# Experts' results in three pairs of PSUM banks with the routing between the gates' halves, and attention's norm and v on ScalarE

## The chip, the cores and the metric

The kernel runs on one core of a Trainium2 chip. The metric is the device time of one launch in microseconds (us); the time before is the median of three runs, 1665.43 us (1664.6 to 1670.61).

## The reference

Input x is 16 batches of 512 tokens of 128 channels. It goes through two layers, each of the form `x = x + attention_like(LN(x)) + feed_forward(LN(x))`.

- Layer 0: causal attention with 16 heads of 8 channels and position slopes, and a feed-forward 128 to 512 to 128 with ternary weights and relu.
- Layer 1: four S4D blocks one after the other (layer norm, long convolution done through a transform, gelu, a 128 to 256 product, a gated half, residual), and a mixture of experts: router logits over 8 experts, softmax, and per token the best expert's 128x128 product times its probability.

```python
xn = _layernorm(x)
x = x + L0_attn(xn) + L0_ffn(xn)
xn = _layernorm(x)
x = x + L1_attn(xn) + L1_ffn(xn)
# L1_ffn: gate = max(softmax(xt @ router_w + router_b)); idx = argmax
#         y = gate * (xt @ expert_w[idx] + expert_b[idx])
```

## The kernel before

Each engine has its own instruction stream, written out by hand as Python classes with the same method names (`slot`, `step`, `turn`), and every hand-over is a semaphore wait on a count. Nothing reorders: the order of the calls is the order of each engine.

**Stage one, `conv_and_attention` (about 0 to 885 us).** `begin` builds the tables of the S4D kernels and takes batches 0 and 1 into their first steps. Then `drive` runs 17 slots, one a batch. In a slot the four groups of heads g = 0 to 3 run interleaved: maxima of the scores (`fill`, VectorE L968 and L962), the exponentials (`tile`, ScalarE L686, one `tile_ps` pair of banks that TensorE may write again only when the exponential before has read it), the causal mask (GpSimd L537), the product with v (`pv`), and small jobs that all go through one bank, `misc_ps`, one after the other. `unit_steps` writes the order: at g = 3, step 1 has `v` (v of the next batch out of `misc_ps`, VectorE L937) and `ln` (statistics of the batch after the next), steps 2 and 3 `oT` and `out`, and step 4 `lnx` (the normalised batch `xn`, VectorE L927, four instructions) ahead of `otr`. The reciprocal root of `ln` is a GpSimd power (L508). `drive`'s slots 0 to 13 have `ln` and `lnx`, 0 to 14 have `v`.

**Stage two, `s4d_and_experts` (about 886 us to the end).** Two groups of eight batches ("streams"). A group first runs the experts of its streams, then 32 `turn`s (8 streams by 4 S4D blocks). In `step` s of a group:

- TensorE transposes stream s (L1823), computes `experts` of stream s-1 in four chunks of 128 tokens (bias L1849, products L1851, 1024 columns, a pair of banks `z_ps[c % 2]`), with the router logits of stream s between chunk 1 and chunk 2 (L1833).
- VectorE adds the gated results of experts 0 to 3 of stream s-2 (`choose`, L1701 and L1704, 16 instructions), with the layer-norm statistics of stream s+2 (L1640, L1648) between chunk 1 and chunk 2, and then runs `route` of stream s-1 (L1662 to L1686, twelve small instructions in a chain, one of which waits for ScalarE's tanh L1570).
- ScalarE scales the results of experts 4 to 7 (`scale`, L1542), normalises stream s+1 (L1524) between the halves, then computes the tanh for `route` and copies the transposed stream (L1575).
- GpSimd sums what ScalarE scaled (L1462, L1464), adds the odd part and the sum into `acc` (L1468, L1470, the "mix") when all is chosen, then computes the reciprocal root of stream s+2 (L1453, L1455), for which ScalarE's normalising waits.

TensorE may write a pair of banks again when both VectorE (`sel`) and ScalarE (`scaled`) have taken the chunk two before. The first S4D turns are laced into the end of the group: turn -4 ahead of step 7, -3 ahead of step 8, -2 and -1 around the halves of step 9; turn 0 begins with the transform of stream 0 (L1888), turn 1 with that of stream 1, each waiting for GpSimd's folds (L1494, L1495). The last four turns of group 0 are laced into steps 0 to 2 of group 1. The S4D turns use `w_ps`, two banks, for the output product (L1902); the experts don't.

Of the kernel before, what the change touches and what calls it, by code (L numbers as in the profile page):

```python
# [125 lines left out]
def conv_and_attention(nc, io, x1_dram, kf, bias_y, NB=B):  # L126
# [19 lines left out]
    with ctx:  # L146
# [15 lines left out]
        rstd = sb("rstd", [P, C])  # L162
        phase = sb("phase", [P, 6])
# [76 lines left out]
        ln_rstd = sem("ln_rstd")  # L240
        ln_done = sem("ln_done")
# [235 lines left out]
        def _(pool):  # L477
            class Pool:
# [68 lines left out]
        def _(act):  # L547
            class Scalar:
# [81 lines left out]
                def begin(self):  # L630
                    self.first_tables()
                    for ci in range(4):
                        self.sines(ci)
                    self.gamma_sums()
                    for ci in range(4, N_CH - 1):
                        self.sines(ci)
                        self.take_k(ci - 4)
                    self.take_k(3)
                    self.take_xT(0, 0)
# [12 lines left out]
                    self.take_transform(0, 1)  # L652
                    self.take_k(7)
                    self.keep_k(1, QN - 1, QN)
                def take_xT(self, n, par):
                    act.wait_ge(xT_put, at(n, 1, 1))
                    nc.scalar.activation(xnT[:, par], misc_ps[:, :], ACT.Copy).then_inc(xT_taken, 1)
# [14 lines left out]
                def slot(self, n, par, front, back, nxt, nxt2):  # L672
                    for g in range(G):
                        m, k = exp_unit(n, g)
                        pm, pk = pv_unit(n, g)
                        for kind, i in unit_steps(g, front, back, nxt, nxt2):
# [36 lines left out]
        def _(dve):  # L713
            class Vector:
# [166 lines left out]
                def begin(self):  # L881
# [12 lines left out]
                    self.apply_norm(0, 0)  # L894
# [10 lines left out]
                    dve.wait_ge(v_zero, 2)  # L905
                    self.take_v(0, 0)
                    self.layer_norm(1, 1)
                    dve.wait_ge(xT_put, 1)
                    self.apply_norm(1, 1)
# [14 lines left out]
                def apply_norm(self, n, par):  # L924
                    dve.wait_ge(ln_rstd, at(n, 1, 1))
                    for c in range(C):
# [7 lines left out]

                def take_v(self, n, par):
                    dve.wait_ge(v_put, at(n, 1, 1))
                    nc.vector.tensor_copy(v_aug[par][:, :, :, 0:HD], misc_ps[:, :].rearrange("p (c h d) -> p c h d", c=C, d=HD)) \  # L937
                        .then_inc(v_taken, 1)


                def slot(self, n, par, front, back, nxt, nxt2):
                    for g in range(G):
# [4 lines left out]
                        for kind, i in unit_steps(g, front, back, nxt, nxt2):  # L947
# [49 lines left out]
                            if kind == "lnx":  # L997
                                dve.wait_ge(xT_put, at(n + 1, 1, 1))
                                self.apply_norm(n + 2, par)
                            if kind == "rest":  # L1000
                                self.rest(n + 1, i)
                            if kind == "v":
                                if back:
                                    dve.wait_ge(pv_done, at(n, G, 0))
                                self.take_v(n + 1, 1 - par)
# [242 lines left out]
def s4d_and_experts(nc, io, x1_dram, out_dram, kf, bias_y, NG=B // 8):  # L1248
# [14 lines left out]
    with ctx:  # L1263
# [252 lines left out]
        def _(act):  # L1516
            class Scalar:
# [16 lines left out]
                def scale(self, n, par, first, chunks):  # L1534

                    for c in chunks:
                        act.wait_ge(gates_ready, at(n, 1, 1))
                        act.wait_ge(ex_put, at(n, C, c + 1))
                        if not (first and c < 2):
                            act.wait_ge(part_done, at(n, C, c - 1))  # L1540
                        for e in range(E_DVE, E):
                            last = nc.scalar.activation(scaled_z[:, c % 2, e - E_DVE], z_ps[c % 2][:, e * D:(e + 1) * D], ACT.Copy,  # L1542
                                                        scale=gates[:, par, c, e:e + 1])
                        last.then_inc(scaled, 1)

# [11 lines left out]
                def step(self, grp, s, first, chunks):  # L1557
# [3 lines left out]
                    if s > NS:  # L1561
                        self.scale(n - 2, s % 2, False, chunks)
                    elif s >= 2:
                        self.scale(n - 2, s % 2, first and s == 2, range(C // 2))
# [51 lines left out]
        def _(dve):  # L1616
            class Vector:
# [33 lines left out]
                def route(self, n, par):  # L1651
# [33 lines left out]
                    after(10)  # L1685
                    nc.vector.tensor_tensor(gates[:, par], best, bc(scale_), ALU.mult).then_inc(gates_ready, 1)  # L1686

                def choose(self, n, s, chunks):
# [4 lines left out]
                    for c in chunks:  # L1693
                        dve.wait_ge(ex_put, at(n, C, c + 1))
                        for e in range(E_DVE):
                            gate = gates[:, s % 2, c, e:e + 1]
                            src = z_ps[c % 2][:, e * D:(e + 1) * D]
# [22 lines left out]
                def step(self, grp, s, first, chunks):  # L1720
# [87 lines left out]
        def _(pe):  # L1808
            mm = nc.tensor.matmul

            class Tensor:
# [24 lines left out]
                def experts(self, n, s, c, grp, first):  # L1836

                    if c >= 2 or not (first and s == 0):
                        pe.wait_ge(sel, at(n, C * E_DVE, (c - 1) * E_DVE))
                        pe.wait_ge(scaled, at(n, C, c - 1))  # L1840
# [5 lines left out]
                    banks = [z_ps[c % 2][:, j * S:(j + 1) * S] for j in range(2)]  # L1846
# [118 lines left out]
```

## Time and profile before

| | |
|---|---|
| median of 3 runs | 1665.43 us |
| the profiled execution | 1666.55 us, span 1664.8 us |
| busy in the span | TensorE 87%, VectorE 77%, ScalarE 53%, GpSimd 49% |
| TensorE's granted clock, mean | 0.959 |
| chain that ended last | TensorE 23%, VectorE 15%, issue 3%, GpSimd 2%, ScalarE 2% |
| stage one, its slots | 45 us a batch |
| experts' stages of the two groups | 907.8 to 1010.6 us and 1286.0 to 1391.9 us |

The span runs from the first instruction to the last of one profiled execution; the rest of its time lies around it. A busy share is of the whole span, over stages that have different limits, so it doesn't say what a stage waits for: that is read from the timeline of the stage. In the rows, PE is TensorE's products, PEld its weight loads, DVE VectorE, ACT ScalarE, POOL GpSimd; L12 is line 12 of the kernel.

### The profile page before, as it was taken

The page shows a single profiled execution, that of the slowest core. Times are in us where ns is not written, and L with a number is a line of the kernel's source. Part 1 is how long each engine was busy: PE and PEld are TensorE (multiplying, and loading weights), DVE is VectorE, ACT ScalarE, POOL GpSimd, SP SyncE. Part 2 cuts the span into 40 slices and gives each one's busy share as a digit, 9 for nine tenths or more (in the row PEclk, how much of TensorE's full clock was granted, in tenths as well). Part 3 has the DMA queues.
Part 4 walks back from the last instruction along what each step waited for, and adds up shares of the span by engine and source line. Part 5 has one row for each costly group of instructions (what it writes and reads, how often), then busy time and mean ns, then how long its engine had stood idle before and what let it go on. Part 6 is the DMA issues. An engine that isn't in the chain of part 4 may idle for free. (4 is left out here: it accounts for less than half of the span.)

```text
span 1664.8 us, 32607 instructions
## 1 busy us (share of the span) xinstructions
PE 1440.9 (87%) x10442; PEld 882.7 (53%) x10442; DVE 1274.7 (77%) x3680; ACT 890.0 (53%) x1757; POOL 819.6 (49%) x1229
## 2 busy tenths in 40 slices
PE   0379899999999999998984987999997887999997
PEld 0355344444444334333332436888885335888886
DVE  7884777877877777887763766888886766888886
ACT  8844566566566666665562544444443544444441
POOL 0020333333333333333331669878873668878873
PEclk9989999999999999999995989999998988999998
DMA  3020111111111111111104000000001000000001
GB/s 121 2 79 19 29 53 53 52 51 51 45 51 45 38 46 51 51 37 41 47 8 123 20 21 13 1 2 1 1 14 32 7 1 1 1 1 2 1 8 45
DMA packets 70318, 52.52 MB, mean 32 GB/s; under 512 B 10049, under 2 KB 68673, under 8 KB 69826
## 3 DMA queue, kind: packets, MB, share of 16 engines
q1 hardware_dynamic: 70210, 51.18, 11.0%
q8 instruction: 55, 0.90, 0.2%
q14 instruction: 53, 0.43, 0.1%
HBM read 17.06 MB, written 8.39 MB: 15 GB/s over the span
## 5 line engine op out<-in xcount | busy, mean ns | idle before, releaser
L686 ACT ACTIVATE p_sb<-tile_ps 128x1024 f32<-128x1024 f32 x320 | 327.2, 1023 | 199.7 <-PE tile_ps L1210 199.7
L537 POOL TENSOR_SCALAR_AFFINE_SELECT p_sb<-p_sb 128x256 f32<-128x256 f32 (+1 forms) x448 | 192.4, 445 | 431.9 <-ACT p_sb L686 428.2
L968 DVE CUSTOM_DVE_ANT_0 fill_ps<-fill_ps,mask_bf 128x512 f32<-128x512 f32 (+1 forms) x512 | 309.2, 648 | 57.6 <-PE fill_ps L1175 53.8
L1227 PE MATMUL o_ps<-p_sb,v_aug 128*32 128x512 f32 (+3 forms) x2048 | 194.5, 454 | 2.3 <-POOL p_sb L537 2.3
L1888 PE MATMUL z_ps<-fold,dft 128*128 128x128 f32 x1536 | 186.0, 279 | 9.2 <-POOL fold L1495 9.2
L1888 PEld LDWEIGHTS z_ps<-fold,dft 128*128 128x128 f32 x1536 | 180.6, 195 | 10.5 <-POOL fold L1495 9.6
L962 DVE TENSOR_REDUCE mx<-fill_ps 128x4 f32<-128x1024 f32 (+1 forms) x128 | 122.1, 954 | 30.9 <-PE fill_ps L1180 30.9
L1851 PE MATMUL z_ps<-ew,xmT 128*128 128x512 f32 x256 | 145.3, 695 | 0.0
L1210 PE MATMUL tile_ps<-qs,ks 64*128 64x512 bf16 (+3 forms) x1024 | 126.1, 304 | 18.9 <-ACT p_sb L686 18.4
L1502 POOL TENSOR_TENSOR yb<-yT,bias_y 128x512 f32<-128x512 f32 x64 | 84.7, 1323 | 112.4 <-DVE yT L1779 112.4
L1175 PE MATMUL fill_ps<-ks,qs 62*128 62x512 bf16 (+3 forms) x1024 | 134.2, 299 | 4.8 <-DMA ks<-parts 2.7
L1902 PE MATMUL w_ps<-wout,yg 128*128 128x256 f32 x512 | 135.0, 409 | 0.1
L1914 PE MATMUL y_ps<-idft,yc 128*128 128x128 f32 x768 | 122.5, 282 | 3.4
L1609 ACT ACTIVATE yg<-yb 128x512 f32<-128x512 f32 x64 | 40.4, 631 | 147.7 <-POOL yb L1502 147.7
L1524 ACT ACTIVATE xh<-h,mrs,rs 128x128 f32<-128x128 f32 x256 | 105.5, 485 | 22.7 <-POOL fold L1509 22.6
L1914 PEld LDWEIGHTS y_ps<-idft,yc 128*128 128x128 f32 x768 | 102.3, 192 | 20.6 <-DVE yc L1771 19.8
L1902 PEld LDWEIGHTS w_ps<-wout,yg 128*128 128x128 f32 x512 | 96.4, 198 | 26.6 <-issue 14.0
L1542 ACT ACTIVATE scaled_z<-z_ps,gates 128x128 f32<-128x128 f32 x256 | 71.4, 373 | 67.4 <-issue 30.0
L1914 PE MATMUL y_ps<-idft,ys 128*128 128x128 f32 x768 | 107.3, 276 | 0.0
L1599 ACT ACTIVATE th<-w_ps 128x512 f32<-128x512 f32 x64 | 38.3, 598 | 125.9 <-PE w_ps L1902 125.9
L1210 PEld LDWEIGHTS tile_ps<-qs,ks 64*128 64x128 bf16 x1024 | 34.2, 94 | 131.9 <-ACT p_sb L686 72.3
L1453 POOL TENSOR_TENSOR rs<-var,mhalf 128x4 f32<-128x4 f32 x80 | 81.5, 1018 | 32.0 <-ACT var L1532 19.2
(191 smaller groups left out, 2860.8 us busy)
## 6 DMA issues: line engine op xcount, KB each, us to landing
qs<-parts SPq DMA_DIRECT2D x96, 128.0 KB, 2.4
ks<-parts SPq DMA_DIRECT2D x96, 128.0 KB, 2.4
x_sb<-in_x SPq DMA_DIRECT2D x16, 256.0 KB, 2.7
x_scratch<-x SPq DMA_DIRECT2D x16, 256.0 KB, 2.3
qs<-mrow SPq DMA_DIRECT2D x128, 4.0 KB
xin<-x_scratch SPq DMA_DIRECT2D x16, 128.0 KB, 2.2
xin<-x_scratch SPq DMA_DIRECT2D x32, 64.0 KB, 2.1
out<-res SPq DMA_DIRECT2D x16, 128.0 KB, 1.9
```

Source lines behind the costliest of these rows:

```text
L537: last = nc.gpsimd.affine_select(out=blk, in_=blk, compare_op=ALU.is_ge, fill=0.0, base=0, pattern=[[0, 4 if i == 4 else 2], [way, P]], ch ...
L686: nc.scalar.activation(p_sb[:, k % 2, i], tile_ps[:, :, :], ACT.Exp).then_inc(exped, 1)
L962: nc.vector.tensor_reduce(dst, src, AX.X, ALU.max).then_inc(reduced, 1)
L968: last = nc.vector.tensor_tensor_reduce(src, src, mask_bf[:, qb % 2, S - width:S], 1.0, LOWEST, ALU.add, ALU.max, mx[:, g % 2, 2 * b + pr, ...
L1175: last = mm(out[:, b, a * stride:a * stride + width], qs[par][rows, 2 * g + pr, qb * P:(qb + 1) * P], ks[par][rows, 2 * g + pr, 0:width], ...
L1210: last = mm(tile_ps[:, b, col:col + S - kb * P], ks[epar][rows, 2 * ek + pr, kb * P:(kb + 1) * P], qs[epar][rows, 2 * ek + pr, kb * P:S], ...
L1227: last = mm(o_ps[32 * j:32 * j + 32, i * P:S], v_aug[ppar][:, i, pk * HG + j, :], p_sb[:, pk % 2, t, b, col:col + S - i * P], start=i == 0 ...
L1524: last = nc.scalar.activation(dst[:, c, :], src[:, c, :], ACT.Identity, bias=mrs[:, par, c:c + 1], scale=rs2[:, par, c:c + 1])
L1851: last = mm(banks[j], xmT[:, s % 2, c * P:(c + 1) * P], ew[:, j * S:(j + 1) * S], start=False, stop=True)
L1888: last = mm(z_ps[cur][:, col * P:(col + 1) * P], dft[:, block_, :], src, start=i == 0, stop=i == len(terms) - 1)
L1902: last = mm(w_ps[:, c, :], yg[:, c * P:(c + 1) * P], wout[:, ly, :], start=False, stop=c % 2 == 1)
L1914: last = mm(y_ps[stream(s, 1) % 2][:, col * P:(col + 1) * P], src[:, f * P:(f + 1) * P], idft[:, block_, :], start=i == 0, stop=i == 2)
```

## The change

Three edits in the experts' stage and two in attention:

- The chunks of streams 3 to 7 go through three pairs of banks, `z_ps[0]`, `z_ps[1]` and `w_ps`; streams 0 to 2 keep the two pairs, since `w_ps` is still in use by the last turns of the group before. The first two transforms of a group wait for all chunks rather than for all but one.
- On VectorE `route` of stream s-1 moves from behind `choose` to between its halves, behind the statistics. Its last instruction waits until ScalarE has done scaling the stream two before, whose place in `gates` it takes.
- On ScalarE the tanh of that `route` moves with it, behind the normalising and ahead of the second half of `scale`.
- In attention, `xn` is computed by ScalarE (Identity with scale `rstd` and bias `shift`), and GpSimd computes `shift` = -mean x rstd with two more small instructions behind the power.
- ScalarE rather than VectorE copies v out of `misc_ps`. Both at the same places of the order.

```diff
@@ attention, GpSimd @@
-                    nc.gpsimd.tensor_tensor(rstd[:, :], rstd[:, :], minus_half[:, :], ALU.pow).then_inc(ln_rstd, 1)
+                    nc.gpsimd.tensor_tensor(rstd[:, :], rstd[:, :], minus_half[:, :], ALU.pow).then_inc(ln_pow, 1)
+                    pool.wait_ge(ln_pow, at(n, 1, 1))
+                    pool.nop(nofuse=True)
+                    nc.gpsimd.tensor_tensor(shift[:, :], mv[:, :, 0], rstd[:, :], ALU.mult).then_inc(ln_shift, 1)
+                    pool.wait_ge(ln_shift, at(n, 1, 1))
+                    pool.nop(nofuse=True)
+                    nc.gpsimd.tensor_scalar(shift[:, :], shift[:, :], -1.0, None, ALU.mult).then_inc(ln_rstd, 1)
@@ attention, ScalarE (and in begin: apply_norm(0, 0) ahead of take_xT(0, 0), take_v(0, 0) and apply_norm(1, 1) at its end) @@
+                def apply_norm(self, n, par):
+                    act.wait_ge(ln_rstd, at(n, 1, 1))
+                    act.nop(nofuse=True)
+                    for c in range(C):
+                        nc.scalar.activation(xn[:, c, :], x_sb[:, par, c, :], ACT.Identity, bias=shift[:, c:c + 1],
+                                             scale=rstd[:, c:c + 1]).then_inc(ln_done, 1)
+                def take_v(self, n, par):
+                    act.wait_ge(v_put, at(n, 1, 1))
+                    nc.scalar.activation(v_aug[par][:, :, :, 0:HD], misc_ps[:, :].rearrange("p (c h d) -> p c h d", c=C, d=HD), ACT.Copy) \
+                        .then_inc(v_taken, 1)
...
+                            if kind == "v":
+                                if back:
+                                    act.wait_ge(pv_done, at(n, G, 0))
+                                self.take_v(n + 1, 1 - par)
+                            if kind == "lnx":
+                                act.wait_ge(xT_put, at(n + 1, 1, 1))
+                                self.apply_norm(n + 2, par)
@@ attention, VectorE: the same calls are taken out @@
-                        nc.vector.tensor_scalar(xn[:, c, :], x_sb[:, par, c, :], mv[:, c, 0:1], rstd[:, c:c + 1],
-                                                ALU.subtract, ALU.mult).then_inc(ln_done, 1)
...
-                    nc.vector.tensor_copy(v_aug[par][:, :, :, 0:HD], misc_ps[:, :].rearrange("p (c h d) -> p c h d", c=C, d=HD)) \
-                        .then_inc(v_taken, 1)
@@ experts @@
+        results = z_ps[0][:, :], z_ps[1][:, :], w_ps[:, :, :].rearrange("p c o -> p (c o)")
+        def result_at(s, c):
+            t = s * C + c
+            if t < 3 * C:
+                return results[t % 2], 2
+            return results[(t - 3 * C + 2) % 3], 0 if t == 3 * C else 3
@@ ScalarE.step @@
-                        self.scale(n - 2, s % 2, first and s == 2, range(C // 2, C))
-                    if 1 <= s <= NS:
-                        act.wait_ge(lg_taken, at(n, 1, 0))
-                        nc.scalar.activation(lg[:, 2], lg[:, 1], ACT.Tanh, scale=0.5).then_inc(r_tanh, 1)
+                        self.tanh(n)
+                        self.scale(n - 2, s - 2, first and s == 2, range(C // 2, C))
+                    if s == 1:
+                        self.tanh(n)
@@ VectorE.route, VectorE.step @@
+                    if not (isinstance(n, int) and n < 2):
+                        dve.wait_ge(scaled, at(n, C, -C))
                     nc.vector.tensor_tensor(gates[:, par], best, bc(scale_), ALU.mult).then_inc(gates_ready, 1)
...
+                        self.route(n - 1, (s - 1) % 2)
                         self.choose(n - 2, s - 2, range(C // 2, C))
-                    if 1 <= s <= NS:
-                        self.route(n - 1, (s - 1) % 2)
+                    if s == 1:
+                        self.route(n - 1, 0)
@@ TensorE.experts, TensorE.turn @@
-                    if c >= 2 or not (first and s == 0):
-                        pe.wait_ge(sel, at(n, C * E_DVE, (c - 1) * E_DVE))
-                        pe.wait_ge(scaled, at(n, C, c - 1))
+                    pair, ago = result_at(s, c)
+                    if ago == 0:
+                        if not first:
+                            pe.wait_ge(gated, at(grp, N_K, 0))
+                    elif c >= 2 or not (first and s == 0):
+                        pe.wait_ge(sel, at(n, C * E_DVE, (c + 1 - ago) * E_DVE))
+                        pe.wait_ge(scaled, at(n, C, c + 1 - ago))
...
-                            pe.wait_ge(sel, at(self.grp, NS * C * E_DVE, (NS * C + k - 1) * E_DVE))
-                            pe.wait_ge(scaled, at(self.grp, NS * C, NS * C + k - 1))
+                            pe.wait_ge(sel, at(self.grp, NS * C * E_DVE, NS * C * E_DVE))
+                            pe.wait_ge(scaled, at(self.grp, NS * C, NS * C))
```

## Rows read from the trace of the kernel before

**Rows 1.** Busy time by stretch: start and end, length, each engine, clock, DMA share, GB/s.

```profile
448.00:496.00 48.00, 44.22 (x384) 19.70 (x385) 38.85 (x116) 29.71 (x37) 19.13 (x38) 1.00 0.20 55
907.50:1010.60 103.10, 90.00 (x272) 38.01 (x273) 70.64 (x272) 52.62 (x183) 66.18 (x96) 0.89 0.12 39
1030.00:1255.00 225.00, 223.35 (x1664) 200.04 (x1663) 190.38 (x518) 102.39 (x274) 179.62 (x222) 1.00 0.02 5
1285.00:1400.00 115.00, 95.78 (x309) 42.23 (x309) 81.19 (x312) 58.10 (x202) 76.22 (x109) 0.88 0.01 3
```

**Rows 2.** Timeline of TensorE, chunks of experts: start, duration, operation, idle before.

```profile
920.17 0.39 PE L1849 MATMUL z_ps<-bias,ones 3*128 3x512 bf16 x2
922.41 0.39 PE L1849 MATMUL z_ps<-bias,ones 3*128 3x512 bf16 x2
...
926.50 0.39 PE L1849 MATMUL z_ps<-bias,ones 3*128 3x512 bf16 x2 [0.99 <-ACT scaled_z L1542]
...
931.40 0.39 PE L1849 MATMUL z_ps<-bias,ones 3*128 3x512 bf16 x2
...
1310.89 0.39 PE L1849 MATMUL z_ps<-bias,ones 3*128 3x512 bf16 x2
```

**Rows 3.** Timeline of VectorE, two runs of `route`, and `choose` behind one.

```profile
903.10 0.19 DVE L1662 TENSOR_TENSOR lg<-y_ps,rb 128x32 f32<-128x32 f32 x1 [3.30 <-PE y_ps L1833]
...
905.37 0.19 DVE L1686 TENSOR_TENSOR gates<-lg,lmx 128x32 f32<-128x32 f32 x1
...
920.89 0.18 DVE L1662 TENSOR_TENSOR lg<-y_ps,rb 128x32 f32<-128x32 f32 x1
...
922.89 0.93 DVE L1680 SCALAR_TENSOR_TENSOR lg<-lg 128x32 f32<-128x32 f32 x1
...
925.21 0.35 DVE L1704 SCALAR_TENSOR_TENSOR acc<-z_ps,gates,xin 128x128 f32<-128x128 f32 x1
```

**Rows 4.** Timeline of GpSimd and ScalarE in the same step.

```profile
922.51 1.27 POOL L1468 TENSOR_TENSOR part<-part,odd 128x512 f32<-128x512 f32 x1
...
925.09 1.02 POOL L1453 TENSOR_TENSOR rs<-var,mhalf 128x4 f32<-128x4 f32 x1
...
927.22 1.68 ACT L1524 ACTIVATE h<-xin,mrs,rs 128x128 f32<-128x128 f32 x4
```

**Rows 5.** Timeline of TensorE and GpSimd late in the experts' stages.

```profile
974.52 0.61 PE L1849 MATMUL z_ps<-bias,ones 3*128 3x512 bf16 x2 [2.53 <-DVE odd L1701]
975.06 3.78 PE L1851 MATMUL z_ps<-ew,xmT 128*128 128x512 f32 x4
...
1018.02 4.57 PE L1888 MATMUL z_ps<-fold,dft 128*128 128x128 f32 x24 [4.58 <-POOL fold L1495]
...
999.08 1.26 POOL L1468 TENSOR_TENSOR part<-part,odd 128x512 f32<-128x512 f32 x1
...
1380.41 1.27 POOL L1468 TENSOR_TENSOR part<-part,odd 128x512 f32<-128x512 f32 x1
```

**Rows 6.** Timeline of one attention slot's seam, all engines, in order of time.

```profile
535.33 0.69 DVE L937 COPY v_aug<-misc_ps 128x512 f32<-128x512 f32 x1
...
540.30 0.66 PE L1144 MATMUL misc_ps<-ident,o_sb 128*128 128x128 f32 x4 [0.56 <-DVE x L1015]
...
541.29 1.11 DVE L927 TENSOR_SCALAR xn<-x_sb,mv,rstd 128x128 f32<-128x128 f32 x4
...
541.86 1.03 ACT L686 ACTIVATE p_sb<-tile_ps 128x1024 f32<-128x1024 f32 x1 [1.60 <-PE tile_ps L1210]
...
543.54 0.28 PE L1139 MATMUL misc_ps<-ident,mx 128*16 128x128 f32 x1 [0.51 <-DVE mx L962]
543.75 0.10 PEld L1210 LDWEIGHTS tile_ps<-qs,ks 64*128 64x128 bf16 x2
```

**Rows 7.** Timeline of VectorE and TensorE at the end of `begin`.

```profile
117.35 2.89 DVE L927 TENSOR_SCALAR xn<-x_sb,mv,rstd 128x128 f32<-128x128 f32 x4 [1.55 <-POOL rstd L508]
...
120.39 1.09 PE L1120 MATMUL misc_ps<-ident,xn 128*128 128x128 f32 x4 [8.92 <-DVE xn L927]
```

More of the change, by code:

```diff
@@ L162, in conv_and_attention @@
         rstd = sb("rstd", [P, C])
+        shift = sb("shift", [P, C])
         phase = sb("phase", [P, 6])
@@ L240, in conv_and_attention @@
         ln_rstd = sem("ln_rstd")
+        ln_pow, ln_shift = sem("ln_pow"), sem("ln_shift")
         ln_done = sem("ln_done")
@@ L638, in begin @@
                     self.take_k(3)
+                    act.wait_ge(k_put, QN)
+                    self.apply_norm(0, 0)
                     self.take_xT(0, 0)
@@ L654, in begin @@
                     self.keep_k(1, QN - 1, QN)
+                    act.wait_ge(v_zero, 2)
+                    self.take_v(0, 0)
+                    act.wait_ge(xT_put, 1)
+                    self.apply_norm(1, 1)
+                def apply_norm(self, n, par):
[8 more added lines that the diff above has]
+                        .then_inc(v_taken, 1)
                 def take_xT(self, n, par):
@@ L893, in begin @@
                     dve.wait_ge(k_put, QN)
-                    self.apply_norm(0, 0)
                     self.head_rows()
@@ L904, in begin @@
                     self.move_k(1, 0, QN - 1)
-                    dve.wait_ge(v_zero, 2)
-                    self.take_v(0, 0)
                     self.layer_norm(1, 1)
-                    dve.wait_ge(xT_put, 1)
-                    self.apply_norm(1, 1)
                     dve.wait_ge(loaded, 16 * N_LOADS)
@@ L922, in layer_norm @@
                     nc.vector.tensor_scalar(rstd[:, :], mv[:, :, 1], EPS, None, ALU.add).then_inc(ln_eps, 1)
-                def apply_norm(self, n, par):
-                    dve.wait_ge(ln_rstd, at(n, 1, 1))
-                    for c in range(C):
-                        nc.vector.tensor_scalar(xn[:, c, :], x_sb[:, par, c, :], mv[:, c, 0:1], rstd[:, c:c + 1],
-                                                ALU.subtract, ALU.mult).then_inc(ln_done, 1)
                 def rest(self, n, which):
@@ L933, in rest @@
                     nc.vector.tensor_tensor(rest[:, which, :], misc_ps[:, :], parts[:, which, 0, :], ALU.subtract).then_inc(qk_rest, 1)
-                def take_v(self, n, par):
-                    dve.wait_ge(v_put, at(n, 1, 1))
-                    nc.vector.tensor_copy(v_aug[par][:, :, :, 0:HD], misc_ps[:, :].rearrange("p (c h d) -> p c h d", c=C, d=HD)) \
-                        .then_inc(v_taken, 1)
                 def slot(self, n, par, front, back, nxt, nxt2):
@@ L996, in slot @@
                                 self.layer_norm(n + 2, par)
-                            if kind == "lnx":
-                                dve.wait_ge(xT_put, at(n + 1, 1, 1))
-                                self.apply_norm(n + 2, par)
                             if kind == "rest":
                                 self.rest(n + 1, i)
[L1002 to L1005, printed above, removed]
                             if kind == "ffn2":
@@ L1532, in negate, with scale @@
                     nc.scalar.activation(var2[:, par], mv2[:, par, :, 1], ACT.Identity, bias=eps_t[:, 0:1]).then_inc(eps, 1)
-                def scale(self, n, par, first, chunks):
+                def scale(self, n, s, first, chunks):
                     for c in chunks:
@@ L1541, in scale, with tanh @@
                         for e in range(E_DVE, E):
-                            last = nc.scalar.activation(scaled_z[:, c % 2, e - E_DVE], z_ps[c % 2][:, e * D:(e + 1) * D], ACT.Copy,
-                                                        scale=gates[:, par, c, e:e + 1])
+                            last = nc.scalar.activation(scaled_z[:, c % 2, e - E_DVE], result_at(s, c)[0][:, e * D:(e + 1) * D],
+                                                        ACT.Copy, scale=gates[:, s % 2, c, e:e + 1])
                         last.then_inc(scaled, 1)
+                def tanh(self, n):
+                    act.wait_ge(lg_taken, at(n, 1, 0))
+                    nc.scalar.activation(lg[:, 2], lg[:, 1], ACT.Tanh, scale=0.5).then_inc(r_tanh, 1)
                 def normalised(self, grp, s, first):
@@ L1561, in step @@
                     if s > NS:
-                        self.scale(n - 2, s % 2, False, chunks)
+                        self.scale(n - 2, s - 2, False, chunks)
                     elif s >= 2:
-                        self.scale(n - 2, s % 2, first and s == 2, range(C // 2))
+                        self.scale(n - 2, s - 2, first and s == 2, range(C // 2))
                         for i in ahead(s - 1) if s > 2 else ():
                             self.normalised(grp, i, first)
-                        self.scale(n - 2, s % 2, first and s == 2, range(C // 2, C))
-                    if 1 <= s <= NS:
-                        act.wait_ge(lg_taken, at(n, 1, 0))
-                        nc.scalar.activation(lg[:, 2], lg[:, 1], ACT.Tanh, scale=0.5).then_inc(r_tanh, 1)
+                        self.tanh(n)
+                        self.scale(n - 2, s - 2, first and s == 2, range(C // 2, C))
+                    if s == 1:
+                        self.tanh(n)
                     if s < NS:
@@ L1696, in choose @@
                             gate = gates[:, s % 2, c, e:e + 1]
-                            src = z_ps[c % 2][:, e * D:(e + 1) * D]
+                            src = result_at(s, c)[0][:, e * D:(e + 1) * D]
                             if e >= 2:
@@ L1845, in experts @@
                         pe.wait_ge(yc_done, at(grp, N_K, c - 1))
-                    banks = [z_ps[c % 2][:, j * S:(j + 1) * S] for j in range(2)]
+                    banks = [pair[:, j * S:(j + 1) * S] for j in range(2)]
                     for j in range(2):
```

## The prediction

> **What bounds the kernel now.** I read the busy time by stretch first. The S4D turns leave nothing: TensorE is busy 223.35 of 225 us at full clock, and the change doesn't touch them. Attention is at 44.22 of 48 us. The slack is in the two experts' stages: 90.00 of 103.10 us and 95.78 of 115 us, at granted clocks of 0.89 and 0.88, so part of even the busy time is slow [rows 1].
>
> Next the timelines there. Chunks follow each other on TensorE at 2.24 us (920.17 to 922.41). Ahead of chunk 2 it stands 0.99 us for the release of a pair of banks, and the step lasts 931.40 - 920.17 = 11.23 us [rows 2]. The circle that sets it: chunk 3's result, VectorE's choice of it (1.04), `route` (920.89 to gates at 925.18: 4.29), the choice of chunk 0 (1.1), then TensorE's chunks 2 and 3 [rows 3]. Late in the stage the S4D statistics join that circle, and TensorE stands 2.53 us; the four products behind it take 3.78 us instead of the 1.98 they take at full clock: the clock fell to its 1.2 GHz level. Last, the transform of stream 1 waits 4.58 us for GpSimd's fold [rows 5], whose engine works without a pause from the mix of stream 6 at 999.08 to that fold.
>
> **The experts' stage, change by change.** With `route` between the halves the circle is broken. `route` of stream s-1 needs the logits that TensorE puts out behind chunk 1 of stream s-2, and it no longer stands between chunk 3 and the next chunk 0. What remains on each engine per stream: TensorE 11.23 - 0.99 = 10.24 us; VectorE 16 choices 4.2, statistics 1.35, `route` 4.3 as now, in all 9.9; GpSimd four sums of 1.22, mix 2.6, root 1.3, in all 8.8; ScalarE less. So TensorE binds, if the banks hold out.
>
> `route` itself: alone it took 2.46 us (903.10 to 905.56), in the step 4.29, with single instructions of 0.19 us grown to 0.93 [rows 3] while the mix ran on GpSimd [rows 4]. I expect the short form or 3 us, since the mix now begins behind the choice of chunk 3 and lies beside choices, which keep their 0.26 us beside GpSimd's work. The Trainium skill, "SBUF — State Buffer", section "Who interferes with whom", says that a VectorE instruction with two SBUF inputs and a GpSimd instruction that reads SBUF exclude each other for a whole instruction. By that rule only the small sums can stretch `route` now and the step stays TensorE's; if instead `route` were 4.29 everywhere, the third case below would come in.
>
> Banks. Streams 0 to 2 have two pairs, and there the held second half costs: chunk 0 of stream k+1 waits for chunk 2 of stream k, which is chosen only behind `route`. In group 0 I lay the step out with these durations: stream 0's chunk 1 is put at 914.6 and chosen until 915.7, statistics until 917.0, `route` with its tanh until 919.5, chunk 2 until 920.6; so stream 1 begins at 920.8 instead of 920.17. Its chunk 2 needs no wait any more (926.1 instead of 926.5). Stream 2: chosen until 926.5, statistics 927.8, `route` until 930.4 (its tanh stands behind the normalising), chunk 2 until 931.5; it begins at 931.65 instead of 931.40. From there chunks 2 and 3 never wait, and from stream 3 on the third pair takes what `route` holds back. So TensorE runs streams 2 to 6 at 10.24 us.
>
> The end point is the mix of stream 6, since GpSimd has no pause behind it. New: 931.65 + 4 x 10.24 = 972.6 for stream 6's first chunk; its fourth chunk starts 7.57 later, is put 2.35 after that, scaled 1.2 and summed 1.3 later: 985.0. Before it was 999.08. GpSimd's work from there to the fold is the same, 18.94 us (999.08 to 1018.02). Gain in group 0: 14.1 us. That contains the lost clock falls, since no wait of TensorE over 1 us is left before. Group 1: stream 2 began at 1310.89 and the mix of stream 6 was at 1380.41, 69.5 us; new 0.1 late and 53.4, gain 16.0 [rows 2, 5].
>
> Costs that I put at nothing: the first transform now waits for all chunks (about 1.3 us), hidden because the second one waits for GpSimd 9 us later anyway; if that cover went, 1.3 a group. `route`'s wait for `scaled` of the stream two before: ScalarE has finished it a step earlier. Together the experts' stages give **30.1 us**.
>
> **Attention.** At a slot's seam VectorE loses v (0.69) and `xn` (1.11) [rows 6]; ScalarE gains both. Four ScalarE instructions of this very form take 1.68 [rows 4], and a copy of 512 columns 0.60, 2.3 us a batch. ScalarE's mean idle time is ample, 18 of 48 us [rows 1], but its exponentials alternate with TensorE through one pair of banks, so place matters. v: its copy would run 535.35 to 535.95, and the exponential behind it starts 0.2 late, which delays one score product by 0.2. `xn`: it runs behind the last exponential of the slot, from 540.2 (0.2 later now) to about 542.0, and the next slot's first exponential, now at 541.86, starts at 541.95. GpSimd's two extra instructions cost it 0.6 us, ready at 539.2, ahead of use.
>
> What TensorE gains: it stands 0.56 for VectorE's addition at 540.30 and 0.51 for VectorE's maximum at 543.54. The first shrinks to 0.2 (less the 0.2 above), the second goes, because VectorE is 1.0 us early. The score product at 543.75 then waits for the exponential that ends at 541.95 + 1.03 = 542.98: it starts at 543.05. So 0.7 us a slot, in 13 slots: **9.1 us**. Bounds: below, all of ScalarE's 2.3 us on the path, 15 x 2.3 = 34 us lost; above, the two waits whole, 1.07 x 14 = 15 us gained. I take the value near the upper end since it follows from the two waits' rows and the exponential's own row.
>
> The Trainium skill, "ScalarE: Activation LUTs", section "Rules for kernel authors", says that adds and multiplies belong on VectorE, not ScalarE. The rows agree on the price (1.68 against 1.11), and by that rule the move loses 0.6 us of engine time a batch; it speaks for the slower rival below, and nothing above rests on it.
>
> `begin`: `xn` of batch 1 took VectorE 2.89 us beside GpSimd's clearing, and TensorE stood 8.92 for it [rows 7]. VectorE's statistics start 0.7 earlier without v, GpSimd adds 0.5, ScalarE needs 1.68: ready 1.7 earlier. I count **1.5 us** (0 to 1.7).
>
> **Sum.** 30.1 + 9.1 + 1.5 = 40.7 us off the profiled execution's 1666.55 gives 1625.9. That execution was 1.1 us above the median of the runs, so 1624.8; I say 1625.
>
> **Rivals.**
> - *A new circle through GpSimd.* VectorE's choice of chunk 3 releases the mix; the root comes behind the mix on GpSimd, ScalarE's normalising behind the root, the tanh behind that, `route`'s tail behind the tanh, then chunks 2 and 3. Worked out: 2.7 + 1.3 + 1.7 + 0.3, tail 1.5 alone or 2.9 as now, choices 2.1: 9.7 to 11.1 us. At the lower end TensorE's 10.24 binds; at 11.1 four steps a group lose 0.85 each, 7 us. Time 1632. For it: the stretched instructions [rows 3]; against: the mix no longer lies beside `route`.
> - *Attention gives nothing.* The alternation of exponential and product eats the 0.7: 1634. For it: ScalarE's exponentials are followed at once by TensorE's products in every step.
> - *Attention slows.* ScalarE's 2.3 us a batch lands on that alternation whole, because the late exponential holds the score product at the head of TensorE's queue, and fills, maxima and the next maximum row stand behind it. It decides from the point where `xn` begins behind 540.5. 15 x 2.3 = 34.5 lost in place of 9.1 gained: 1668.5, slower than before.
> - *More than forecast.* `route` short everywhere and both waits of attention whole, and a shorter start of streams 1 and 2: 1616.
> - *The held half costs in every step* (the third pair doesn't help): 12.5 us a step by the two-pair layout; 8 steps lost at 1.3 each with their clock falls: 1655.
>
> **Numbers.** Forecast 0.55, own range 1620 to 1631; new circle 0.17; attention nothing 0.11; more 0.09; held half 0.04; attention slower 0.04. Range 1611 to 1643. A difference under 0.5% (8 us) can't be told from none. Faster by more than that: 0.94; within: 0.04; slower: 0.02.
>
> **What would show it.** TensorE's chunks of streams 3 to 6 at 10.2 us a stream with no wait over 0.3 us and no products over 2 us; `route` at 2.5 to 3.3 us; mix of stream 6 about 14 and 16 us earlier, and 18.9 us from there to the second transform; slots of 44.2 instead of 45 us; S4D turns unchanged. It is wrong if ScalarE's `xn` starts so late that the slot's first exponential moves past 542.3, or if TensorE waits for `sel` behind `route` in streams 3 to 6.

## The result, and the profile after

The changed kernel takes 1611.76 us (median of 4 runs, 1609.17 to 1612.57), the one before, run beside it, 1665.3 us (4 runs, 1664.6 to 1670.61): ratio 0.967, 95% interval 0.966 to 0.969. That is 53.5 us less, where 40.7 were forecast. The profiled execution has a span of 1610.7 us at a mean granted clock of 0.971; before it was 1664.8. The difference of the spans is 54.1 us, and the landmarks of the two traces divide it so:

| stretch, on TensorE | before | after | gained | forecast |
|---|---|---|---|---|
| start to the first experts' chunk | 907.84 | 884.74 | 23.1 | 10.6 |
| from there to the second transform, group 0 | 110.18 | 96.13 | 14.05 | 14.1 |
| S4D turns, to the first chunk of group 1 | 267.97 | 269.17 | -1.2 | 0 |
| experts of group 1, to its second transform | 113.36 | 94.91 | 18.45 | 16.0 |
| from there to the end | 265.45 | 265.75 | -0.3 | 0 |

The experts' stages came out as forecast. The stretch that ends with attention gained more than twice its forecast; 2.7 us of its 23.1 are not the change's, as the experiments show.

First the windows of the changed kernel (columns as in [rows 1]; the same lengths, begun where the stage now begins).

```profile
448.00:496.00 48.00, 45.16 (x396) 19.49 (x389) 37.41 (x111) 33.12 (x45) 18.74 (x39) 1.00 0.18 50
884.40:987.50 103.10, 92.52 (x329) 45.31 (x330) 69.07 (x299) 57.69 (x198) 78.94 (x113) 0.92 0.13 42
1000.00:1225.00 225.00, 219.90 (x1645) 197.41 (x1643) 191.88 (x533) 101.65 (x274) 177.51 (x218) 1.00 0.02 6
1249.50:1364.50 115.00, 106.94 (x448) 59.94 (x447) 82.92 (x339) 66.25 (x223) 91.83 (x131) 0.94 0.01 3
```

In attention VectorE has 1.4 us less in 48, ScalarE 3.4 us more than before (37.41 for 38.85, 33.12 for 29.71), and TensorE gets through 396 products instead of 384: a slot's 44.95 us have become 43.68. In the experts' windows the clock rose from 0.89 to 0.92 and from 0.88 to 0.94, and TensorE's work of the next stage is already in them.

Next TensorE's chunks of group 0, the counterpart of [rows 2] and [rows 5]: the first chunks of streams 1, 2, 3, 6 and 7, and the first two transforms.

```profile
898.58 0.39 PE L1882 MATMUL z_ps<-bias,ones 3*128 3x512 bf16 x2 [0.50 <-DVE odd L1732]
909.36 0.39 PE L1882 MATMUL z_ps<-bias,ones 3*128 3x512 bf16 x2 [0.54 <-DVE odd L1732]
919.52 0.39 PE L1882 MATMUL w_ps<-bias,ones 3*128 3x512 bf16 x2
...
950.02 0.39 PE L1882 MATMUL w_ps<-bias,ones 3*128 3x512 bf16 x2
...
959.75 0.39 PE L1882 MATMUL z_ps<-bias,ones 3*128 3x512 bf16 x2
...
971.66 2.92 PE L1921 MATMUL z_ps<-fold,dft 128*128 128x128 f32 x24 [2.90 <-POOL fold L1516]
980.87 5.49 PE L1921 MATMUL z_ps<-fold,dft 128*128 128x128 f32 x24 [6.30 <-POOL fold L1516]
```

With two pairs a stream takes 10.8 us (898.58 to 909.36) and has a wait of half a microsecond for VectorE's choice of chunk 2; with three it takes 10.17 (919.52 to 950.02 is three streams) and has none. The stage still ends on GpSimd: its wait has grown from 4.58 to 6.30 us, and the transform behind it takes 5.49 us where the one before it took 2.92. That engine and `route` in stream 5's step, the counterpart of [rows 3, 4]:

```profile
942.13 1.27 POOL L1489 TENSOR_TENSOR part<-part,odd 128x512 f32<-128x512 f32 x1
...
945.48 0.18 DVE L1688 TENSOR_TENSOR lg<-y_ps,rb 128x32 f32<-128x32 f32 x1
...
945.95 0.73 POOL L1483 TENSOR_TENSOR scaled_z<-scaled_z 128x256 f32<-128x256 f32 x1
...
946.13 0.60 DVE L1695 SCALAR_TENSOR_TENSOR lg<-lg,rev 128x32 f32<-128x32 f32 x1
...
948.45 0.19 DVE L1714 TENSOR_TENSOR gates<-lg,lmx 128x32 f32<-128x32 f32 x1
```

`route` now takes 3.16 us (945.48 to 948.64) in place of 4.29, and 2.46 alone. Most of the 0.70 us of stretching that is left is the 0.60 us of an instruction that takes 0.19 alone: it ends when GpSimd's sum of 0.73 us beside it does. The long mix (942.13) is over before `route` begins.

Last the seam of a slot (the end of one slot and the start of the next), the counterpart of [rows 6]: it is the same slot, 10.23 us earlier where both kernels still agree (an exponential at 537.47 is now at 527.24).

```profile
529.61 0.66 PE L1155 MATMUL misc_ps<-ident,o_sb 128*128 128x128 f32 x4
...
530.02 1.64 ACT L675 ACTIVATE xn<-x_sb,shift,rstd 128x128 f32<-128x128 f32 x4
...
531.55 1.01 ACT L714 ACTIVATE p_sb<-tile_ps 128x1024 f32<-128x1024 f32 x1
...
532.28 0.28 PE L1150 MATMUL misc_ps<-ident,mx 128*16 128x128 f32 x1
...
532.62 0.39 PE L1221 MATMUL tile_ps<-qs,ks 64*128 64x512 bf16 x2
...
533.94 0.66 PE L1131 MATMUL misc_ps<-ident,xn 128*128 128x128 f32 x4
```

Move these by 10.23 us and lay them beside [rows 6]. The product behind VectorE's addition is at 539.84 instead of 540.30 (0.46 gained), the transposes of the maxima at 542.51 instead of 543.54 (1.03), the next scores at 542.85 instead of 543.75 (0.90). The transposes of `xn`, which before stood 0.23 us for VectorE's `mrow` behind that maximum, are at 544.17 instead of 545.37 (1.20). Their row in the kernel before:

```profile
545.37 0.65 PE L1120 MATMUL misc_ps<-ident,xn 128*128 128x128 f32 x4 [0.23 <-DVE mrow L980]
```

### The profile page after: what moved, and what is told of

It reads as the page before. It is cut to its first block and busy times, and to the rows that moved or that the text cites. A ratio compares the mean times of both kernels' runs of the same rounds, so it can differ in the third digit from the quotient of the medians.

```text
span 1610.7 us, 32690 instructions
## 1 busy us (share of the span) xinstructions
PE 1422.9 (88%) x10442; PEld 882.4 (55%) x10442; DVE 1233.5 (77%) x3600; ACT 922.3 (57%) x1837; POOL 826.3 (51%) x1261
## 5 line engine op out<-in xcount | busy, mean ns | idle before, releaser
L1947 PEld LDWEIGHTS y_ps<-idft,yc 128*128 128x128 f32 x768 | 102.8, 193 | 20.4 <-DVE yc L1800 19.6
L1884 PE MATMUL z_ps<-ew,xmT 128*128 128x512 f32 x200 | 103.1, 639 | 0.0
L1947 PEld LDWEIGHTS y_ps<-idft,ys 128*128 128x128 f32 x768 | 97.1, 194 | 0.0
```

Of the source, the lines that this page charges most:

```text
L1884: last = mm(banks[j], xmT[:, s % 2, c * P:(c + 1) * P], ew[:, j * S:(j + 1) * S], start=False, stop=True)
L1947: last = mm(y_ps[stream(s, 1) % 2][:, col * P:(col + 1) * P], src[:, f * P:(f + 1) * P], idft[:, block_, :], start=i == 0, stop=i == 2)
```

## The experiments

All ratios are to the kernel before, run beside them on the same chip (its medians were 1665.4, 1664.7 and 1663.9 us beside the first, second and last four kernels). "Now" is the changed kernel, 1611.8, which ran beside a median of 1665.3; so a difference from "now" in microseconds also holds up to 1.4 us between the rounds.

**The two halves apart.** `attn_alone` is the function of convolution and attention after the change with the experts' function of before; `experts_alone` is the reverse.

> Only attention's part of the change (ScalarE takes v and the norm); experts as before. Theory A (the surplus over the forecast lies in attention's seams: maxima row and its successor, two waits that the forecast did not price): a slot of 43.7 us instead of 44.95, first experts' chunk some 23 us earlier, time 1665.3 - 22.9 = 1642.4. Rival B (attention gives the forecast 10.6 and the experts' stages give 43): 1654.7.

Measured: 1642.3 us, ratio 0.9861 [0.9844, 0.9877]; the first experts' chunk is at 885.59, slots take 43.68 us. (Theory A says that the forecast had priced neither wait; it had priced the first, the 0.51 us at the maxima row, and not its successor.)

> Only the experts' part (three pairs of banks, route between the halves); attention as before. Theory A: 14.1 us from group 0, 18.5 from group 1, 1.5 given back in the S4D turns, time 1665.3 - 31.1 = 1634.2. Rival B (the experts' stages give 43): 1622.

Measured: 1632.4 us, ratio 0.9806 [0.9790, 0.9822]. The two gains, 23.0 and 33.0 us, sum to 56.0 against 53.5: they are independent within the scatter. Theory A holds and B falls, the surplus is attention's. One row of `experts_alone` bounds how well a trace can divide it. Its attention is, line for line, that of the kernel before, whose first chunk came at 907.84:

```profile
904.23 0.61 PE L1871 MATMUL z_ps<-bias,ones 3*128 3x512 bf16 x2 [4.24 <-DMA bias<-bias_parts]
```

Two executions of the same attention stage differ by 3.6 us: 1.4 of it in slot 0, and 2.1 in the last 32 products with v, at a granted clock of 0.66 over 870 to 880 in the kernel before and of 1.00 at the same place in `experts_alone`, where they take 2.36 us. In the kernel before they take 4.50:

```profile
873.12 4.50 PE L1227 MATMUL o_ps<-p_sb,v_aug 128*32 128x512 f32 x32 [0.66 <-POOL p_sb L537]
```

In the changed kernel these products take 3.85 us. So of the 23.1 us in the table above 2.7 are not the change's: the 1.5 of slot 0 (from the transposes of batch 1 to those of batch 2 it is 65.51 us in the kernel before, 64.11 in `experts_alone` with the same attention, 64.00 in the changed kernel), and the 1.2 behind the last maxima row of the stage, a stretch in which the two traces of the old attention differ by 2.2. Some 20.4 are left, within the interval of the medians' 23.0 (20 to 26).

**Which of the two moved pieces.** `v_only` puts the norm back on VectorE, `xn_only` puts v back:

```
v_only:   act: - kind "lnx": apply_norm     dve: + kind "lnx": apply_norm     pool: - shift chain
xn_only:  act: - kind "v":   take_v         dve: + kind "v":   take_v
```

> The changed kernel with the norm back on VectorE; ScalarE keeps v. Theory A1 (VectorE's whole chain through the seam starts 0.68 us earlier when v is gone, and TensorE's waits at the addition and at the maxima row shrink with it): slots of about 44.3 us, and begin's 1.7 us lost again, time about 1622.5. Rival B1 (v alone gives nothing, because ScalarE's exponential behind it is 0.2 us late; all of the gain is the norm's): slots of 44.95, time about 1633.

Measured: 1626.3 us, ratio 0.9770 [0.9754, 0.9787], slots of 44.65 us.

> The changed kernel with v back on VectorE; ScalarE keeps the norm. Theory A1: the wait of 0.56 us for VectorE's addition stays, those of 0.51 and 0.23 behind the maxima row go: slots of about 44.2 us, time about 1620. The two singles together give more than both at once, because they shorten the same VectorE chain. Rival B1 (all of the gain is the norm's): slots of 43.7, time 1612.

Measured: 1615.7 us, ratio 0.9703 [0.9678, 0.9728], slots of 44.01 us. TensorE in one seam, first of `v_only`, then of `xn_only`:

```profile
535.92 0.66 PE L1144 MATMUL misc_ps<-ident,o_sb 128*128 128x128 f32 x4
...
539.35 0.28 PE L1139 MATMUL misc_ps<-ident,mx 128*16 128x128 f32 x1 [0.69 <-DVE mx L966]
...
541.18 0.65 PE L1120 MATMUL misc_ps<-ident,xn 128*128 128x128 f32 x4 [0.23 <-DVE mrow L984]
```

```profile
531.92 0.66 PE L1155 MATMUL misc_ps<-ident,o_sb 128*128 128x128 f32 x4 [0.56 <-DVE x L1026]
...
534.59 0.28 PE L1150 MATMUL misc_ps<-ident,mx 128*16 128x128 f32 x1
...
536.12 0.55 PE L1131 MATMUL misc_ps<-ident,xn 128*128 128x128 f32 x3
```

This is the clean answer: v's move removes the wait of 0.56 at the addition, and part of it comes back at the maxima (0.69 instead of 0.51), so a slot gains 0.3. The norm's move removes the waits of 0.51 and 0.23 and gains 0.9. The two sum to 1.24, and both at once gain 1.26 (44.94 to 43.68, over ten slots). Both expectations were wrong in the split: I had v at 0.65 and the norm at 0.75 a slot, and thought that they overlap. They add: each removes waits that the other leaves. The truth lies between my theory and B1 (all is the norm's): 0.3 a slot is v's, 0.9 the norm's.

**How near ScalarE is to the path.** `norm_more` adds two instructions ahead of the norm:

```
+ for c in range(2):
+     nc.scalar.activation(pad[:, c * D:(c + 1) * D], x_sb[:, par, c, :], ACT.Identity, bias=shift[...], scale=rstd[...])
  self.apply_norm(n + 2, par)
```

> The changed kernel, where ScalarE in each slot with a batch two ahead does two more normalising instructions (0.82 us) ahead of the norm, into a spare buffer. In the changed kernel the exponential behind the norm starts 0.35 us behind its scores and TensorE stands 0.25 for it. Theory A1 (from here every tenth that ScalarE is later stands on the path): 14 slots lose 0.8 each, time about 1623. Rival E (ScalarE's idle time of the slot, 18 of 48 us before the change, takes it up): under 0.2 a slot, 1612 to 1615.

Measured: 1618.7 us, ratio 0.9723 [0.9704, 0.9742]; slots of 44.44 us, 0.77 longer than now.

```profile
538.77 0.39 PE L1226 MATMUL tile_ps<-qs,ks 64*128 64x512 bf16 x2 [0.82 <-ACT p_sb L714]
```

The two instructions take 0.87 us in the trace and put the norm 0.77 later; on an engine that idles 15 of 48 us they cost 0.77 a slot, so ScalarE's mean idle time is no cover here. The whole kernel lost 7 us and not the 11 of the expectation: in the trace the transposes of the last batch are 10.0 us later than in the changed kernel, the first experts' chunk 7.7. What gave 2.3 back there was not followed; the last 32 products with v account for 1.5 (2.36 us for 3.85).

`split_norm` tries the reverse, the norm's last part behind the exponential:

```
- self.apply_norm(n + 2, par)                              # kind "lnx"
+ self.apply_norm(n + 2, par, range(C - 1))
+ if i == 0 and g == 0 and back and nxt:                   # behind the first exponential
+     self.apply_norm(n + 1, 1 - par, range(C - 1, C))
```

> The changed kernel, where the norm's fourth part stands behind the first exponential of the next slot instead of ahead of it. Theory A1: that exponential starts 0.35 us sooner, TensorE's wait of 0.25 for it goes, and the transposes that read the norm come 1.4 us later than its end; 14 slots gain 0.25 each, time about 1608. Rival E: no gain, 1612, because TensorE's next instructions wait for VectorE's maxima row at the same moment.

Measured: 1610.2 us, ratio 0.9671 [0.9652, 0.9690], which can't be told from now. A slot takes 43.61 us, 0.07 less. Rival E holds, with its reason:

```profile
530.96 1.02 ACT L714 ACTIVATE p_sb<-tile_ps 128x1024 f32<-128x1024 f32 x1
...
532.28 0.39 PE L1223 MATMUL tile_ps<-qs,ks 64*128 64x512 bf16 x2
...
533.22 0.28 DVE L1000 SCALAR_TENSOR_TENSOR mrow<-misc_ps,mrow 16x128 bf16<-16x128 f32 x1
...
533.63 0.65 PE L1133 MATMUL misc_ps<-ident,xn 128*128 128x128 f32 x4
```

The exponential starts sooner and the wait for it is gone: the scores follow the transposes of the maxima by 0.21 us instead of 0.34. So the product itself had stood only 0.13 for it; the 0.25 of the expectation is the idle time of the weight load. Of these 0.13 TensorE gives 0.03 to 0.10 back at the transposes of `xn`. In this seam they start 0.13 behind the end of VectorE's `mrow` (533.50), as in the kernel before (0.12), where the profile puts their wait down to `mrow`; in the changed kernel they start 0.23 behind it. Later is costly, and sooner gained nothing that can be measured.

**Which half of the experts' part.** `two_pairs` uses two pairs of banks for all streams, with `route` between the halves; `route_back` has three pairs, with `route` and its tanh behind the fourth choice.

```
two_pairs:   - if t < 3 * C:                   + if t < NS * C:
route_back:  - route(n - 1, ...) ; choose(..., range(C // 2, C))
             + choose(..., range(C // 2, C)) ; route(n - 1, ...)      (and the tanh in the same way)
```

> The changed kernel with only two pairs of banks for all streams; the routing stays between the gates' halves. Theory A (the move alone breaks most of the circle: streams 1 to 2 of the changed kernel, which have two pairs, already take 10.8 us against 10.17 with three): 10 streams lose 0.6 us each, time about 1618. Rival C (the prediction's held half: 12.5 us a stream): 10 streams lose 2.3 each, time about 1635.

Measured: 1613.3 us, ratio 0.9690 [0.9666, 0.9714], not to be told from now. Chunks 0 of streams 2 to 4, and the second transform:

```profile
909.55 0.39 PE L1882 MATMUL z_ps<-bias,ones 3*128 3x512 bf16 x2 [0.52 <-DVE odd L1732]
...
920.29 0.39 PE L1882 MATMUL z_ps<-bias,ones 3*128 3x512 bf16 x2 [0.51 <-DVE odd L1732]
...
931.04 0.39 PE L1882 MATMUL z_ps<-bias,ones 3*128 3x512 bf16 x2 [0.52 <-DVE odd L1732]
...
982.18 4.59 PE L1921 MATMUL z_ps<-fold,dft 128*128 128x128 f32 x24 [6.28 <-POOL fold L1516]
```

10.75 us a stream where statistics stand ahead of `route`; from stream 4 on, without them, 10.17 as with three pairs. The held half of the prediction costs 0.6 and not 2.3 us, and in the first four streams alone. Theory A had it in ten streams, so its 1618 was too much.

> The changed kernel with the routing and its tanh back behind the fourth choice; the three pairs stay. Theory A (a third pair gives TensorE 2.2 us more lead, so that choice, 4.3 us of routing and the next choice, 6.4 us, end before TensorE comes to its fourth chunk 7.9 us later): no wait, 10.2 us a stream, time 1612 to 1616. Rival C (the circle needs the move too): 11.2 us a stream as before in 10 streams, time about 1624.

Measured: 1620.7 us, ratio 0.9732 [0.9701, 0.9763]: 9 us slower than now, and between the two theories' times. Streams 3 and 4 run at 10.17 us without a wait, as theory A has it, but then:

```profile
949.18 0.39 PE L1880 MATMUL z_ps<-bias,ones 3*128 3x512 bf16 x2 [0.30 <-DVE odd L1728]
...
960.07 0.39 PE L1880 MATMUL w_ps<-bias,ones 3*128 3x512 bf16 x2 [0.65 <-DVE odd L1728]
...
970.96 0.39 PE L1880 MATMUL z_ps<-bias,ones 3*128 3x512 bf16 x2 [1.88 <-DVE odd L1728]
```

VectorE is the one waited for. The same stage there, GpSimd's mix and two instructions of `route`:

```profile
954.55 1.26 POOL L1489 TENSOR_TENSOR part<-part,odd 128x512 f32<-128x512 f32 x1
...
954.92 0.93 DVE L1705 SCALAR_TENSOR_TENSOR lg<-lg 128x32 f32<-128x32 f32 x1
...
956.32 0.87 DVE L1713 TENSOR_TENSOR gates<-lg,lmx 128x32 f32<-128x32 f32 x1
```

`route` lies beside the mix again, with 0.93 and 0.87 us for instructions of 0.19, and takes 4.6 (952.57 to 957.19). The S4D statistics join it, VectorE falls behind, and more banks only put that off. Against `attn_alone` (1642.3) the three pairs alone are worth 21.6 us, the moved `route` alone 29.0, both 30.5. They are two cures for one circle. The move does two things at once, it takes `route` out of the circle and away from the long mix (3.16 us for 4.29), and no run separates them.

**What ends the stage.** `late_mix` takes the wait of 6.30 us for what it is, GpSimd's order of work. The last stream's second pair of sums and its mix (two sums of 1.2 us, two additions of 1.27) go behind S4D turns 3 to 6; `late_mix0` puts them behind turns 0 to 3.

```
- if s >= 2:
+ if s >= 2 and not (s == NS + 1 and C - 1 in chunks):
      self.sum_scaled(grp * NS + s - 2, s - 2, chunks)
...
+ self.since = 0 if k == 0 else self.since + 1            # at the end of GpSimd's turn
+ if self.since in (3, 4, 5, 6):
+     self.late(...)                                      # one of the four pieces
```

> The changed kernel, where GpSimd does the last stream's second half of sums and its mix (two sums of 1.2 us, two additions of 1.3) behind the S4D turns 3 to 6 of the group instead of ahead of the fold for the second transform. Theory A (the second transform waits for GpSimd alone, and from turn 3 GpSimd stands 1 to 2.5 us a turn): it starts 5.1 us sooner in each group and runs at full clock (2.9 us instead of 5.5 and 4.6): 5 to 7 us a group, time 1598 to 1602. Rival D (the additions push ys and the folds of later turns, or VectorE's chain holds the first turns anyway): all but 1 us of it is given back, time 1610.

Measured: 1600.6 us, ratio 0.9615 [0.9591, 0.9639].

> As late_mix, with the four deferred pieces behind turns 0 to 3, where GpSimd has no pause. Theory A: the first inverse transform waits for ys 1.2 us longer and the next folds for 1.2 each, so that 2 to 3 us a group of late_mix's gain are lost: 1603 to 1607. Rival D: 1612.

Measured: 1604.6 us, ratio 0.9636 [0.9610, 0.9662]. Both in the ranges of theory A; the two are ordered as expected, though their intervals overlap. `late_mix` at the same place:

```profile
969.29 7.22 PE L1942 MATMUL z_ps<-fold,dft 128*128 128x128 f32 x48 [2.88 <-POOL fold L1522]
...
980.24 2.84 PE L1942 MATMUL z_ps<-fold,dft 128*128 128x128 f32 x24
...
999.32 0.46 PE L1968 MATMUL y_ps<-idft,yc 128*128 128x128 f32 x2 [0.89 <-DVE yc L1821]
```

The first two transforms follow each other (48 products in 7.22 us, part of them at the low clock: 0.76 granted), and the third starts 96.5 us behind the first chunk (883.71) instead of 104.5. Of these 7.9 us 2.0 go again before the first chunk of group 1, in the turns where the additions now lie and TensorE waits for VectorE's `yc`, as above; how much each of the two does was not measured. In group 1 the third transform comes 5.4 us sooner and 0.4 go again. The medians give 5.6 a group.

**Whether the third pair matters then, and the best version.** `late_two` is `late_mix` with two pairs throughout, `best` is `late_mix` with `split_norm`.

> The kernel with GpSimd's last sums deferred (1600.6), with only two pairs of banks for all streams. Theory F (a third pair is worth 0.57 us in each of three streams a group, hidden in the changed kernel behind GpSimd's end of the stage, and laid bare where GpSimd's end is shorter): time 1603 to 1604. Rival (it is worth nothing in either): 1600.6.

Measured: 1601.7 us, ratio 0.9632 [0.9612, 0.9651]. The median is 1.1 above `late_mix`, less than the 3 of theory F, and no difference is resolved.

> Both: GpSimd's last sums deferred, and the norm's fourth part behind the exponential. Theory A1 with A: 1600.6 - 3.6 = 1597. Rival E: 1600.6.

Measured: 1600.1 us, ratio 0.9606 [0.9589, 0.9623]: the same as `late_mix`, so A1's 3.6 us are not there in either pair. `late_mix` and `best` beat both kernels, the changed one by 11 us in the medians and by 9.5 for `late_mix` in the ratios.

## Why the prediction was right and where it was wrong

Right, with its sizes: the experts' stages. Forecast 30.1 us. In the trace it is 14.05 and 18.45, less 1.5 in the S4D turns; alone, 33.0 by the medians. Streams at 10.17 us for 10.24, `route` at 3.16 for "the short form or 3 us", the mix of stream 6 77.7 us behind the first chunk for 77.2, from there to the second transform 18.4 for 18.94. (GpSimd did pause there before, 0.50 us at 1003.55 for ScalarE, which the prediction took for no pause; that pause is gone.) Two misses nearly cancel in it: streams 1 and 2 began 13.8 and 24.6 us behind the first chunk, for 13.0 and 23.8 laid out, since TensorE's products of chunk 1 took 2.85 us at a lower clock. Group 1 gave 2.5 more, 1.5 of it before its stream 2. The Trainium skill, "SBUF — State Buffer", section "Who interferes with whom": by its rule of exclusion only the small sums could stretch `route` now, and the trace agrees: 0.60 us beside a sum, 0.19 without one; `route_back` shows the other side of it.

Right in the mechanism, but not needed as told: the third pair. The prediction let `route` between the halves cost a held second half with two pairs and had the third pair take it. `two_pairs` has the same time. The move alone breaks the circle; the third pair alone gives 21.6 of the 30.5 us. The rival "the held half costs in every step" had the mechanism too large (2.3 us for 0.6), and its time of 1655 doesn't follow from its terms: 8 steps at 1.3 us are 10.4, and for the clock falls that would make up the rest it has no number.

Wrong in size: the step "0.7 us a slot, in 13 slots: 9.1 us". The stretch to the first experts' chunk is nearly the whole miss (12.5 us of the trace's 13.4): 5.6 of it in the 13 slots, 4.2 in later ones that were not counted, 2.7 not the change's. The attention part measured 23.0 us alone; in the trace 1.5 of it is in `begin`, as forecast.
- *The slot.* 1.26 us in the steady slots, 14.7 over 13 of them (one, 226.77 to 271.83, gained 0.1). The forecast priced the two waits of [rows 6] and let the score product behind the late exponential set the gain. That product came 0.9 earlier, not 0.7, since ScalarE was done with the norm a little sooner. And it stopped there: the transposes of `xn` behind it stood another 0.23 for `mrow`, the next VectorE instruction of the same chain, which went too. The upper bound of the text, "the two waits whole", was no upper bound, for a chain that starts 1.0 us earlier also takes the waits further down.
- *The count.* The norm moves in 14 slots and v in 15, and the forecast multiplied by 13. Slot 0 shows no gain (64.00 us for the 64.11 of `experts_alone`). From the transposes of the last batch to the last maxima row of the stage the gain is 4.2 us, against either trace of the old attention (87.05 and 87.08 us before, 82.85 after). 3.1 of them lie at one seam, 770 to 792, that the forecast never looked at. There the kernel before stood for VectorE's maxima, and then ran slow (the eight products take 1.06 us elsewhere):

```profile
777.52 0.29 PE L1175 MATMUL fill_ps<-ks,qs 62*128 62x128 bf16 x4 [1.30 <-DVE mx L968]
...
778.92 1.59 PE L1227 MATMUL o_ps<-p_sb,v_aug 128*32 128x512 f32 x8
```

In the changed kernel neither is there.

Of the rivals, "more than forecast" came nearest (1616 was its time), in part by luck. It held "both waits of attention whole", and that came; but it held a shorter start of streams 1 and 2 too, which came later than laid out, and in its place stand the third wait and the uncounted slots. "Attention slows" failed at its own test: the exponential is at 541.78 in the old time, ahead of 542.3. `norm_more` shows that the rival's mechanism is real and was near: 0.77 us a slot for 0.87 us of work. On this the rule of the Trainium skill, "ScalarE: Activation LUTs", section "Rules for kernel authors", that adds and multiplies belong on VectorE, was right on the price (1.64 us against 1.11) and wrong as advice here: 0.5 us more engine time a batch bought 0.9 us of a slot.

## What to carry to other kernels

When work leaves an engine in a pipelined loop, follow its chain past the first waits that shrink, until the loop closes, and then count every iteration with that seam, the last ones too, and look at their rows: they can hold a wait that the steady ones don't. Mean idle time says nothing on whether an engine can take more; the instruction behind the new one, and what queues behind that, does. After a stage is sped up, look at which engine ends it: here an order of GpSimd's work that costs nothing to change was worth some 10 us more, and the third pair of banks, on top of the moved `route`, nearly nothing.

## What the hardware showed that I had not expected

- The same attention code reached the experts' stage at 907.84 in one profiled execution and at 904.23 in another. That is 3.6 us of 900, in two places, so a stage's gain from one trace of each kernel can be off by as much.
- A wait of 1.30 us of TensorE at 777.52 was followed by a granted clock of 0.86 over 780 to 790. In `experts_alone`, with the same attention, the wait at that seam is 1.55 us and the same eight products take 1.93. In the changed kernel the wait is gone, and the clock is 1.00 over 752 to 772.
- In the changed kernel both experts' groups end on two TensorE waits, of some 3 us and of 4 to 6, and three of the four transforms behind them take 4.6 to 5.5 us in place of 2.92: part of them runs at the 1.2 GHz level (granted 0.50 over 980.87 to 986.30). In group 0 the wait of 6.30 us was followed by 2.6 us more (5.49 for 2.92) in the work behind it. Where `late_mix` cut the second wait of group 1 to 1.21 us, that transform ran in 2.94. The length of the wait alone doesn't decide it: behind 2.90 us the first transform of group 0 took 2.92, behind 2.86 us that of group 1 took 5.5.
